# Order of scores, weighted sums and key means on TensorE in a 16-pair attention stage, with four exponential buffers in place of six

## The chip, the cores and the metric

The kernel runs on one core of a Trainium2 chip. The metric is the device time of one execution in microseconds. Before the change it took 2618.08 us (median of three runs, 2617.34 to 2618.87). The core's engines run side by side and meet through semaphores: TensorE (PE, matmuls; PEld is its loading of weights), VectorE (DVE), ScalarE (ACT), GpSimd (POOL), and SyncE (SP), which starts most DMAs.

## The reference, cut to what matters

The program is two transformer layers on 2 x 2048 tokens of 256 channels: linear attention, a mixture of 8 experts, a full softmax attention, and a second mixture of experts. The change touches only the softmax attention of the second layer, 16 heads of 16 channels over each batch of 2048 tokens:

```python
q = proj_h(v @ Wq.T)
k = proj_h(v @ Wk.T)
vv = jnp.transpose((v @ Wv.T).reshape(B, T, h, dh), (0, 2, 1, 3))
sc = (-jnp.einsum('bhqi,bhki->bhqk', q[..., :1], k[..., :1]) + jnp.einsum('bhqc,bhkc->bhqk', q[..., 1:], k[..., 1:])) / dh ** 0.5
at = jax.nn.softmax(sc, axis=-1)
out = jnp.einsum('bhqk,bhkc->bhqc', at, vv)
```

## The kernel before, in words

Function `attention` works through 16 pairs `p` of heads (8 pairs of heads in each of 2 batches). In a pair there are `ST` = 32 steps. A step takes one tile of 128 keys (`kt = step // 2`) and one half of the 2048 queries, 1024 of them for each of the two heads. In the trace a step is made of these pieces:

- **S0 and S1**, `scores(p, step, 0)` and `scores(p, step, 1)` (L1561): the products of 128 keys with 512 queries, for both heads, one matmul each. The two heads' matmuls sit in the upper and the lower 64 rows of the array and run together. Each of the two calls fills one of the two buffers of `psS` (128 x 1024) and first waits (`raised`) until ACT has read what that buffer held one step before.
- **E0 and E1** (L1661): ACT's exponentials, one of 128 x 1024 for each buffer of `psS`, written to `pexp`. A step has two, the stage 1024. The code counts them by `u = (p * ST + step) * 2 + n`.
- **W**, `weigh(p, step)` (L1575): 4 matmuls (128 x 32 weights, 512 columns, float32, each of them two instructions in the trace) which multiply a step's exponentials by the values and accumulate in `psO`, in one of its two halves `y = step % 2`. It waits until both exponentials of its own step are written.
- **M**, `means(q, n)` (L1588): one matmul of the queries of a later pair with sums over groups of 4 keys, whose maximum DVE takes (L1675). It serves the shift of that pair's exponentials. 474 of the 512 steps have one: the last pair and the last 6 steps of the pair before have none. An M waits until DVE has reduced the M before it.

In four steps of a pair TensorE also turns something: the finished outputs of the pair before (`turn_out`, L1620, 4 transposes, in steps 3 and 5), and the shift of the next pair (`turn_shift`, L1612, 16 transposes, in steps 27 and 29). DVE copies `psO` out at the end of a pair (`take_out`, L1713), divides, and once in a pair sums the keys (`sum_keys`, L1670, at step 10).

The order of each engine's work is written out by hand in the four blocks of `attention`. TensorE takes its queue in this order, and a wait stops all behind it. Before the change one step on it is: S0 of this step, W of the step two before, S1 of this step, M. `pexp` has 6 buffers (three steps), and ACT may write a buffer once W has read it (`weighed`, which starts at 6 so that the first six buffers are free).

Of the kernel before, what the change touches and what calls it, by code (L numbers as in the profile page):

```python
# [23 lines left out]
P = 128  # L24
# [13 lines left out]
BANK = 512  # L38
# [1430 lines left out]
def attention(nc, k):  # L1469
# [17 lines left out]
    AHEAD = 6  # L1487
    TURNS = (ST - 5, ST - 3)
    with Stage(nc, "at") as s:
        pexp = s.sb("pexp", [P, 6, UN])  # L1490
        vst = s.sb("vst", [P, 2, 2, KT16, VW])
        ksumT = s.sb("ksumT", [P, 2, TS // GM], BF16)
        mx = s.sb("mx", [P, ST])
# [38 lines left out]
        with nc.Block() as block:  # L1532

            @block.gpsimd
            def _(pool):
                def take_v(p):
                    pool.tensor_copy(vst[:, p % 2, :, :, 0:D],  # L1537
                                     batch(p)[:, :, p % HPAIR * 2 * D:(p % HPAIR + 1) * 2 * D].rearrange("p t (h d) -> p h t d", h=2)
                                     ).then_inc(v_ready, 1)

                pool.memset(vst[:, :, :, :, :], 0.0).then_inc(start, 1)
                pool.wait_ge(start, 1)
                pool.memset(vst[:, :, :, :, D:D + 1], 1.0).then_inc(start, 1)
                pool.wait_ge(start, 2)
                take_v(0)
                take_v(1)
                for p in range(2, NPAIR):

                    pool.wait_ge(weighed, 6 + (p - 1) * ST * 2)
                    take_v(p)  # L1550

            @block.tensor
            def _(pe):
                def scores(p, step, n):
                    kt, c = step // 2, (step % 2) * 2 + n
                    u = (p * ST + step) * 2 + n

                    pe.wait_ge(raised, u + 1)
                    for hh in range(2):
                        r = slice(hh * HR, (hh + 1) * HR)  # L1560
                        mm = pe.matmul(psS[:, n, hh * BANK:(hh + 1) * BANK], keys(k.KT, p)[r, kt * P:(kt + 1) * P],  # L1561
                                       keys(k.QT, p)[r, c * BANK:(c + 1) * BANK], start=True, stop=True)
                    mm.then_inc(scored, 1)

                def weigh(p, step):
                    kt, y = step // 2, step % 2

                    pe.wait_ge(raised, (p * ST + step) * 2 + 4)
                    if kt == 0:
                        if p:  # L1570
                            pe.wait_ge(o_out, 2 * (p - 1) + y + 1)
                        pe.wait_ge(v_ready, p + 1)
                    for g in range(4):
                        n, hh = g // 2, g % 2
                        mm = pe.matmul(psO[g * VW:(g + 1) * VW, y, :], vst[:, p % 2, hh, kt, :],  # L1575
                                       pexp[:, (p * ST + step) % 3 * 2 + n, hh * BANK:(hh + 1) * BANK],
                                       start=(kt == 0), stop=(kt == KT16 - 1))
                    mm.then_inc(weighed, 2)

                def means(p, n):  # L1580
                    if n == 0:
                        pe.wait_ge(k_ready, p + 1)
                    if p * ST + n:

                        pe.wait_ge(reduced, p * ST + n)
                    hh, t = n % 2, n // 2
                    r = slice(hh * HR, (hh + 1) * HR)
                    pe.matmul(psM[:, :], keys(k.QT, p)[r, t * P:(t + 1) * P], ksumT[r, p % 2, :],  # L1588
                              start=True, stop=True).then_inc(maxed, 1)

                def first_means(p, t):
                    at = p * KT16 + t
                    if t == 0:
                        pe.wait_ge(k_ready, p + 1)
                    if at >= 3:

                        pe.wait_ge(reduced, 2 * (at - 3) + 2)
                    for hh in range(2):
                        r = slice(hh * HR, (hh + 1) * HR)
                        pe.matmul(early(at)[:, hh, :], keys(k.QT, p)[r, t * P:(t + 1) * P], ksumT[r, p % 2, :],  # L1600
                                  start=True, stop=True).then_inc(maxed, 1)

                def turn_shift(p, half):
                    pe.wait_ge(shifted, p + 1)
                    use = x_use["shift", p, half]
                    if use:
                        pe.wait_ge(x_free, use)
                    view = psX[:, :].bitcast(F16)
                    for hh in range(2):
                        row = hh * HR + ROW  # L1610
                        for n in range(KT16 // 2):
                            mm = pe.transpose(view[row:row + 1, n * P:(n + 1) * P],  # L1612
                                              shift[:, (half * (KT16 // 2) + n) * 2 + hh, :], k.identh[:, :])
                    mm.then_inc(x_turned, 1)

                def turn_out(p, y):
                    pe.wait_ge(o_out, 2 * p + y + 1)
                    pe.wait_ge(x_free, x_use["out", p, y])
                    for c in range(4):
                        mm = pe.transpose(psX[:, c * P:(c + 1) * P], oT[:, y, c * P:(c + 1) * P], k.ident[:, :])  # L1620
                    mm.then_inc(x_turned, 1)

                pe.wait_ge(start, 2)
                for t in range(KT16):
                    first_means(0, t)
                for t in range(AHEAD // 2):
                    first_means(1, t)
                for half in range(2):
                    turn_shift(0, half)

                pe.wait_ge(reduced, ST + AHEAD)
                for p in range(NPAIR):
                    pe.wait_ge(q_ready, 4 * (p + 1))
                    for step in range(ST):
                        scores(p, step, 0)
                        if step >= 2:
                            weigh(p, step - 2)
                        elif p:
                            weigh(p - 1, ST - 2 + step)
                        scores(p, step, 1)  # L1640
                        q, n = mean_at(p, step)
                        if q < NPAIR:
                            means(q, n)
                        if step in (3, 5) and p:
                            turn_out(p - 1, step // 4)
                        if step in TURNS and p + 1 < NPAIR:
                            turn_shift(p + 1, TURNS.index(step))
                weigh(NPAIR - 1, ST - 2)
                weigh(NPAIR - 1, ST - 1)
                for y in range(2):  # L1650
                    turn_out(NPAIR - 1, y)

            @block.scalar
            def _(act):
                act.sem_inc(raised, 2)

                for u in range(NPAIR * ST * 2):
                    act.wait_ge(scored, u + 1)

                    act.wait_ge(weighed, u + 1)  # L1660
                    act.activation(pexp[:, u % 6, :], psS[:, u % 2, :], ACT.Exp,  # L1661
                                   scale=D ** -0.5 / (QS * QS)).then_inc(raised, 1)

            @block.vector
            def _(dve):
                dve.sem_inc(weighed, 6)

                def sum_keys(p):
                    with nc.allow_low_precision(reason="the shift need not be exact"):
# [37 lines left out]

                def take_out(p, y):

                    dve.wait_ge(weighed, 6 + (p * ST + ST - 2 + y + 1) * 2)  # L1710
                    if p:
                        dve.wait_ge(x_turned, x_use["out", p - 1, y] + 1)
                    dve.tensor_copy(oT[:, y, :], psO[:, y, :]).then_inc(o_out, 1)  # L1713
# [22 lines left out]
                put_shift(0, 1)  # L1736
                for p in range(NPAIR):
                    for step in range(ST):
                        if step == 1 and p:
                            take_out(p - 1, 0)  # L1740
                            take_out(p - 1, 1)
                        q, n = mean_at(p, step)
                        if q < NPAIR:
                            reduce(q, n)
                            if n == ST - 1:
                                make_shift(q)
                        if step == 10 and p + 2 < NPAIR:
                            sum_keys(p + 2)
                        if step in (3, 5) and p:
                            divide(p - 1, step // 4)  # L1750
                        if step in TURNS and p + 1 < NPAIR:
                            put_shift(p + 1, TURNS.index(step))
# [447 lines left out]
```

## Time and profile before

| | us |
|---|---|
| median of three runs | 2618.08 |
| the profiled execution | 2617.34 |
| its span in the trace | 2615.5 |
| the attention stage, from the first exponential to the last weighted sum | 803 to 1799.5 |
| ACT busy in the stage | 968.06 |
| PE busy in the stage | 985.10 |

The span is cut into 40 slices of 65 us each in the page; the stage is slices 13 to 28. The rows that matter are in the section of rows below: first the stage as a whole, then single steps, where the start of each instruction can be read. In the timeline neighbouring instructions of one kind are merged: `x4` on an ACT row is four exponentials, the first of which begins at the row's start; the last one lasts 1.02 us, so that the spacing of their starts is (length - 1.02) / (count - 1). An idle time in brackets is that of the engine just before the row, with the one that ended it.

### The profile page before, as it was taken

What the parts mean: (1) busy time and instruction counts of PE and PEld (TensorE: products, weight loads), DVE (VectorE), ACT (ScalarE), POOL (GpSimd) and SP (SyncE); (2) the same over time, 40 slices, a digit from 0 to 9 for tenths busy, and PEclk for the clock granted to TensorE, in tenths of its full rate; (3) what the DMA queues carried; (4) which work ended last, traced back from release to release, by engine and by line L of the source; (5) the groups of instructions that cost most, each with busy time, mean ns of one, the idle gap of its engine ahead of it and who ended that gap; (6) DMA issues with size and microseconds to landing.
All of it is one profiled execution on the core that took longest, in us unless ns stands there. A gap on an engine that the chain in (4) does not pass through costs nothing. (4 is left out here: it accounts for less than half of the span.)

```text
span 2615.5 us, 41239 instructions
## 1 busy us (share of the span) xinstructions
PE 2241.7 (86%) x12824; PEld 1058.3 (40%) x12825; DVE 1267.7 (48%) x2731; ACT 1490.9 (57%) x2463; POOL 383.2 (15%) x628
## 2 busy tenths in 40 slices
PE   4995799922978999999999999999157999999993
PEld 3783555511651222222222222224124666666662
DVE  5566422254885444444444444421465444444444
ACT  2212433213766999999999999997643222222220
POOL 0030366640000000000000000000001222222220
PEclk9998899965998999999999999999678999999996
DMA  5001122253100000000000000003353444434445
GB/s 179 1 1 65 33 79 78 74 187 124 36 14 1 1 1 1 1 1 1 1 1 1 1 1 1 1 1 102 93 169 103 122 121 118 120 118 118 120 116 210
DMA packets 106610, 164.39 MB, mean 63 GB/s; under 512 B 9592, under 2 KB 82032, under 8 KB 106480
## 3 DMA queue, kind: packets, MB, share of 16 engines
q1 hardware_dynamic: 91696, 121.24, 15.1%
q0 software_dynamic: 13632, 37.24, 4.3%
q10 hardware_dynamic: 1152, 4.19, 0.4%
q8 instruction: 79, 1.29, 0.2%
q14 instruction: 51, 0.42, 0.0%
HBM read 123.06 MB, written 39.58 MB: 62 GB/s over the span
## 5 line engine op out<-in xcount | busy, mean ns | idle before, releaser
L1661 ACT ACTIVATE at_pexp<-at_psS 128x1024 f32<-128x1024 f32 x1024 | 968.1, 1023 | 59.9 <-PE at_psS L1561 56.9
L1675 DVE TENSOR_REDUCE at_mx<-at_psM 128x1 f32<-128x512 f32 x474 | 327.5, 691 | 478.4 <-PE at_psM L1588 478.4
L1575 PE MATMUL at_psO<-at_pexp,at_vst 128*32 128x512 f32 x4096 | 546.5, 606 | 0.1
L1561 PE MATMUL at_psS<-l1c_QT,l1c_KT 64*128 64x512 f16 x2048 | 404.3, 387 | 12.2 <-ACT at_pexp L1661 6.1
L1561 PEld LDWEIGHTS at_psS<-l1c_QT,l1c_KT 64*128 64x128 f16 x2048 | 100.7, 93 | 616.7 <-ACT at_pexp L1661 555.7
L1988 PE MATMUL ex_psH<-wide_wgu,ex_xT 128*128 x852 | 339.7, 549 | 0.1
L2032 ACT ACTIVATE ex_sg<-ex_bias 128x228 f32<-128x228 f32 x213 | 83.7, 393 | 287.9 <-DVE ex_bias L2058 287.9
L2058 DVE TENSOR_TENSOR ex_bias<-ex_psH,ex_bias 128x456 f32<-128x456 f32 x213 | 134.7, 633 | 198.5 <-PE ex_psH L1988 197.3
L1988 PEld LDWEIGHTS ex_psH<-wide_wgu,ex_xT 128*128 128x128 f32 x852 | 157.4, 191 | 138.1 <-issue 138.0
L1005 POOL DMA_INDIRECT expert_rows<-ex_y,ex_odx x142 | 140.4, 989 | 397.8 <-issue 281.4
L2011 PE MATMUL ex_psY<-wide_w2b,ex_hT 114*128 (+1 forms) x852 | 196.0, 380 | 0.7 <-DVE ex_y L2077 0.7
L1588 PE MATMUL at_psM<-at_ksumT,l1c_QT 64*128 64x512 bf16 x474 | 179.2, 378 | 0.6
L2011 PEld LDWEIGHTS ex_psY<-wide_w2b,ex_hT 114*128 114x128 f32 (+1 forms) x852 | 156.5, 190 | 19.6 <-issue 1.3
L999 POOL DMA_INDIRECT ex_xg<-normed,ex_idx x142 | 139.6, 983 | 112.0 <-POOL ex_odx L990 97.6
L1055 PE MATMUL ex_psH<-l_w,ex_xT 128*128 x284 | 141.9, 623 | 5.3 <-issue 1.1
L1537 POOL COPY at_vst<-wide_x 128x512 f32<-128x512 f32 x16 | 9.7, 608 | 898.7 <-PE at_psO L1575 898.6
L1575 PEld LDWEIGHTS at_psO<-at_pexp,at_vst 128*32 128x32 f32 x4096 | 80.9, 108 | 130.1 <-issue 121.6
L266 PE MATMUL w_ps<-top_ident,w_raw 128*128 128x128 f32 x128 | 23.3, 333 | 116.3 <-DMA w_raw<-in_L_attn_Wq 90.6
L1116 DVE TENSOR_SCALAR ex_y<-ex_psY,top_wgt 128x256 f32<-128x256 f32 x71 | 34.3, 484 | 176.8 <-DMA expert_rows<-ex_y,ex_odx 94.9
L2024 ACT ACTIVATE ex_xT<-ex_psX 128x256 f32<-128x256 f32 x71 | 27.2, 383 | 157.5 <-PE ex_psX L1977 157.5
L1093 ACT ACTIVATE ex_hT<-ex_psG 128x256 f32<-128x256 f32 x71 | 27.2, 383 | 132.1 <-PE ex_psG L1064 132.1
L985 POOL CAST ex_idx<-top_tok 128x1 uint32 (+1 forms) x142 | 28.6, 201 | 427.4 <-POOLq L74 304.1
(335 smaller groups left out, 2696.0 us busy)
## 6 DMA issues: line engine op xcount, KB each, us to landing
ex_bias<-in_L_ffn_bg SPq DMA_DIRECT2D x71, 342.0 KB, 4.7
ex_bias<-in_L_ffn_b SPq DMA_DIRECT2D x71, 342.0 KB, 5.1
normed<-rt_area SPq DMA_DIRECT2D x16, 512.0 KB, 2.6
lm_y<-expert_rows SPq DMA_DIRECT2D x16, 512.0 KB
cb_y<-expert_rows SPq DMA_DIRECT2D x16, 512.0 KB, 9.6
w_raw<-in_L_ffn_w SPq DMA_DIRECT2D x24, 256.0 KB, 4.2
wide_wgu<-in_L_ffn_Wg SPq DMA_DIRECT2D x8, 684.0 KB
wide_wgu<-in_L_ffn_W SPq DMA_DIRECT2D x8, 684.0 KB
```

The lines of the kernel that those rows point to most:

```text
L999: pool.indirect_dma_start(xg[:, g, :], None, k.xn_d, bass.IndirectOffsetOnAxis(idx[:, g, :], 0)).then_inc(got[g], 16)
L1005: pool.indirect_dma_start(k.y_d, bass.IndirectOffsetOnAxis(odx[:, j, :], 0), y[:, j, :], None).then_inc(put[j], 16)
L1055: mm = pe.matmul(psH[:, j, :], xT[:, j, kk, :], k.w13[:, ds(e, 1), kk, :].rearrange("p a c -> p (a c)"), start=(kk == 0), stop=(kk == KC - 1))
L1561: mm = pe.matmul(psS[:, n, hh * BANK:(hh + 1) * BANK], keys(k.KT, p)[r, kt * P:(kt + 1) * P], keys(k.QT, p)[r, c * BANK:(c + 1) * BANK], s ...
L1575: mm = pe.matmul(psO[g * VW:(g + 1) * VW, y, :], vst[:, p % 2, hh, kt, :], pexp[:, (p * ST + step) % 3 * 2 + n, hh * BANK:(hh + 1) * BANK] ...
L1588: pe.matmul(psM[:, :], keys(k.QT, p)[r, t * P:(t + 1) * P], ksumT[r, p % 2, :], start=True, stop=True).then_inc(maxed, 1)
L1661: act.activation(pexp[:, u % 6, :], psS[:, u % 2, :], ACT.Exp, scale=D ** -0.5 / (QS * QS)).then_inc(raised, 1)
L1675: dve.tensor_reduce(mx[:, n:n + 1], psM[:, :], AX.X, ALU.max).then_inc(reduced, 1)
L1988: mm = pe.matmul(psH[:, n, 0:G2].rearrange("p (n c) -> p n c", n=2), xT[:, j, kk, :], k.wgu[:, ds(e, 1), kk, :, n * HW:(n + 1) * HW].rearr ...
L2011: mm = pe.matmul(psY[:, 0:C], hT[0:rows, j, g, :], k.w2b[0:rows, ds(e, 1), g, :].rearrange("p a c -> p (a c)"), start=(g == 0), stop=(g == ...
L2032: act.activation(sg[:, n, :], bias[:, st.slot(1, BR), n, 0, :], ACT.Silu).then_inc(gated, 1)
L2058: dve.tensor_tensor(hb, psH[:, n, 0:G2].rearrange("p (n c) -> p n c", n=2), hb, ALU.add).then_inc(added, 1)
```

## The change

Three things change together, all of them in `attention`. TensorE's step is put in another order: S0 and S1 of this step follow each other, then W of the step before (not of the one two before), then M and the turnings. `pexp` has 4 buffers in place of 6, and the counts that start at 6 start at 4. On DVE the copies out of `psO` stand in step 0 of the next pair and no longer in step 1, since the last W of a pair now stands in step 0.

```diff
-        pexp = s.sb("pexp", [P, 6, UN])
+        pexp = s.sb("pexp", [P, 4, UN])
...
-                    pool.wait_ge(weighed, 6 + (p - 1) * ST * 2)
+                    pool.wait_ge(weighed, 4 + (p - 1) * ST * 2)
...
-                                       pexp[:, (p * ST + step) % 3 * 2 + n, hh * BANK:(hh + 1) * BANK],
+                                       pexp[:, y * 2 + n, hh * BANK:(hh + 1) * BANK],
...
                     for step in range(ST):
                         scores(p, step, 0)
-                        if step >= 2:
-                            weigh(p, step - 2)
+                        scores(p, step, 1)
+                        if step:
+                            weigh(p, step - 1)
                         elif p:
-                            weigh(p - 1, ST - 2 + step)
-                        scores(p, step, 1)
+                            weigh(p - 1, ST - 1)
                         q, n = mean_at(p, step)
...
-                weigh(NPAIR - 1, ST - 2)
                 weigh(NPAIR - 1, ST - 1)
...
-                    act.activation(pexp[:, u % 6, :], psS[:, u % 2, :], ACT.Exp,
+                    act.activation(pexp[:, u % 4, :], psS[:, u % 2, :], ACT.Exp,
...
-                dve.sem_inc(weighed, 6)
+                dve.sem_inc(weighed, 4)
...
-                    dve.wait_ge(weighed, 6 + (p * ST + ST - 2 + y + 1) * 2)
+                    dve.wait_ge(weighed, 4 + (p * ST + ST - 2 + y + 1) * 2)
...
-                        if step == 1 and p:
+                        if step == 0 and p:
                             take_out(p - 1, 0)
                             take_out(p - 1, 1)
```

TensorE's instructions around the first turning of outputs, in pair 1, before the change. `at_psS` is written by the scores (two matmuls for a call), `at_psO` by W, `at_psM` by M, `at_psX` by the turning:

```order
L1561 MATMUL at_psS<-l1c_QT,l1c_KT 128x512 x2
L1575 MATMUL at_psO<-at_pexp,at_vst 32x512 x4
L1561 MATMUL at_psS<-l1c_QT,l1c_KT 128x512 x2
L1588 MATMUL at_psM<-at_ksumT,l1c_QT 128x512
L1620 MATMUL at_psX<-top_ident,at_oT 128x128 x4
L1561 MATMUL at_psS<-l1c_QT,l1c_KT 128x512 x2
L1575 MATMUL at_psO<-at_pexp,at_vst 32x512 x4
L1561 MATMUL at_psS<-l1c_QT,l1c_KT 128x512 x2
L1588 MATMUL at_psM<-at_ksumT,l1c_QT 128x512
```

The same place on TensorE after the change:

```order
L1561 MATMUL at_psS<-l1c_QT,l1c_KT 128x512 x4
L1575 MATMUL at_psO<-at_pexp,at_vst 32x512 x4
L1588 MATMUL at_psM<-at_ksumT,l1c_QT 128x512
L1620 MATMUL at_psX<-top_ident,at_oT 128x128 x4
L1561 MATMUL at_psS<-l1c_QT,l1c_KT 128x512 x4
L1575 MATMUL at_psO<-at_pexp,at_vst 32x512 x4
L1588 MATMUL at_psM<-at_ksumT,l1c_QT 128x512
```

The second call of scores has moved ahead of W, and M now follows W directly. No instruction is added or removed.

DVE's instructions at the change from pair 0 to pair 1, before (`at_mx` is written by the reductions of M, `at_oT` by `take_out`, `l1c_QT` by the copies of the shift):

```order
L1675 TENSOR_REDUCE at_mx<-at_psM 128x1 x2
L1703 COPY l1c_QT<-at_psX 1x1024 x2
L1675 TENSOR_REDUCE at_mx<-at_psM 128x1 x3
L1713 COPY at_oT<-at_psO 128x512 x2
L1675 TENSOR_REDUCE at_mx<-at_psM 128x1 x3
```

and after (its lines stand one higher in the changed file):

```order
L1674 TENSOR_REDUCE at_mx<-at_psM 128x1 x2
L1702 COPY l1c_QT<-at_psX 1x1024 x2
L1674 TENSOR_REDUCE at_mx<-at_psM 128x1 x2
L1712 COPY at_oT<-at_psO 128x512 x2
L1674 TENSOR_REDUCE at_mx<-at_psM 128x1 x4
```

The two copies out of `psO` have moved ahead of one reduction.

## Rows read from the trace of the kernel before

**Rows 1.** The page: busy tenths of PE in 40 slices.

```profile
PE   4995799922978999999999999999157999999993
```

**Rows 2.** Stage: length, PE, PEld, DVE, ACT, POOL busy (x), granted clock, DMA share, GB/s.

```profile
803.00:1799.50 996.50, 985.10 (x7214) 222.10 (x7214) 446.97 (x729) 968.06 (x1024) 8.52 (x14) 1.00 0.00 1
```

**Rows 3.** Groups of instructions, 803 to 1800 us: busy, mean ns | idle before, releaser.

```profile
L1661 ACT ACTIVATE at_pexp<-at_psS 128x1024 f32<-128x1024 f32 x1024 | 968.1, 1023 | 59.9 <-PE at_psS L1561 56.9
L1575 PE MATMUL at_psO<-at_pexp,at_vst 128*32 128x512 f32 x4096 | 546.5, 606 | 0.1
...
L1588 PE MATMUL at_psM<-at_ksumT,l1c_QT 64*128 64x512 bf16 x474 | 179.2, 378 | 0.6
```

**Rows 4.** Timeline of two usual steps, ACT's exponentials and PE's matmuls.

```profile
1400.04 3.85 ACT L1661 ACTIVATE at_pexp<-at_psS 128x1024 f32<-128x1024 f32 x4
...
1401.11 0.39 PE L1561 MATMUL at_psS<-l1c_QT,l1c_KT 64*128 64x512 f16 x2
...
1401.43 1.07 PE L1575 MATMUL at_psO<-at_pexp,at_vst 128*32 128x512 f32 x8
1401.87 2.01 ACT L1661 ACTIVATE at_pexp<-at_psS 128x1024 f32<-128x1024 f32 x2
1402.43 0.39 PE L1561 MATMUL at_psS<-l1c_QT,l1c_KT 64*128 64x512 f16 x2
...
1402.66 0.38 PE L1588 MATMUL at_psM<-at_ksumT,l1c_QT 64*128 64x512 bf16 x1
...
1402.94 0.39 PE L1561 MATMUL at_psS<-l1c_QT,l1c_KT 64*128 64x512 f16 x2
```

**Rows 5.** Busy time in these two steps, each from one S0 to the next.

```profile
1401.11:1402.94 1.83, 1.83 (x14) 0.37 (x15) 0.69 (x1) 1.83 (x3) 0.00 (x0) 1.00 0.05 9
1402.94:1404.85 1.91, 1.91 (x14) 0.36 (x15) 0.69 (x1) 1.91 (x3) 0.00 (x0) 1.00 0.00 0
```

**Rows 6.** Timeline of ACT over a pair, 1440 to 1504 us.

```profile
1440.86 40.42 ACT L1661 ACTIVATE at_pexp<-at_psS 128x1024 f32<-128x1024 f32 x43 [0.29 <-PE at_psS L1561]
...
1482.88 2.85 ACT L1661 ACTIVATE at_pexp<-at_psS 128x1024 f32<-128x1024 f32 x3 [0.30 <-PE at_psS L1561]
...
1503.28 40.42 ACT L1661 ACTIVATE at_pexp<-at_psS 128x1024 f32<-128x1024 f32 x43 [0.29 <-PE at_psS L1561]
```

**Rows 7.** Timeline around a change of pair, where S0 follows M at once.

```profile
1490.87 0.38 PE L1588 MATMUL at_psM<-at_ksumT,l1c_QT 64*128 64x512 bf16 x1
...
1491.07 0.39 PE L1561 MATMUL at_psS<-l1c_QT,l1c_KT 64*128 64x512 f16 x2
...
1491.89 1.32 DVE L1713 COPY at_oT<-at_psO 128x512 f32<-128x512 f32 x2
```

**Rows 8.** Timeline of PE at a turning of outputs.

```profile
1500.64 0.38 PE L1588 MATMUL at_psM<-at_ksumT,l1c_QT 64*128 64x512 bf16 x1
...
1501.53 0.39 PE L1561 MATMUL at_psS<-l1c_QT,l1c_KT 64*128 64x512 f16 x2
```

**Rows 9.** Timeline of PE at a turning of the shift.

```profile
1480.05 0.38 PE L1588 MATMUL at_psM<-at_ksumT,l1c_QT 64*128 64x512 bf16 x1
...
1481.13 0.39 PE L1561 MATMUL at_psS<-l1c_QT,l1c_KT 64*128 64x512 f16 x2
```

**Rows 10.** Busy time at the stage's start and in its last pair.

```profile
803.00:806.00 3.00, 2.40 (x10) 0.27 (x6) 0.69 (x1) 2.85 (x4) 0.00 (x0) 0.50 0.00 0
1738.89:1798.31 59.42, 54.93 (x394) 11.89 (x390) 2.87 (x8) 59.07 (x64) 0.00 (x0) 1.00 0.00 1
```

**Rows 11.** Timeline of PE at the stage's start.

```profile
806.59 1.93 PE L1575 MATMUL at_psO<-at_pexp,at_vst 128*32 128x512 f32 x8
808.46 0.61 PE L1561 MATMUL at_psS<-l1c_QT,l1c_KT 64*128 64x512 f16 x2
```

**Rows 12.** Timeline of DVE around the sum of keys.

```profile
1448.55 0.69 DVE L1675 TENSOR_REDUCE at_mx<-at_psM 128x1 f32<-128x512 f32 x1 [1.21 <-PE at_psM L1588]
1449.16 2.28 DVE L1670 TENSOR_REDUCE at_ksumT<-l1c_KT 128x512 bf16<-128x2048 f16 x1
```

## The prediction, written before the changed kernel was timed

> **What bounds the kernel now.** I read the views in this order: the page's slices, to find the stage that the change touches; the busy times of that stage; its groups of instructions, to see who waits for whom; then the timeline of a few steps. Slices 13 to 28 are the attention stage, with PE at 9 tenths or more in all but its edges [rows 1]. In it PE is busy 985 of 996.5 us, ACT 968, and DVE 447, at a granted clock of 1.00 [rows 2]. So two engines are each close to full and neither alone explains the length: 1024 exponentials start 996 / 1024 = 0.97 us apart, although three in a row take 2.85 us with 1.02 for the last, which is a spacing of (2.85 - 1.02) / 2 = 0.915 us where nothing holds them [rows 6]. The groups say that ACT's idle time ends with the scores [rows 3].
>
> The timeline tells why. An exponential E0 starts at 1400.04 and ends 1.02 us later, at 1401.06. S0 of the next step, which refills its buffer, starts at 1401.11, W at 1401.43, S1 at 1402.43, and the E1 that S1 feeds starts at 1402.86 (the row from 1401.87 is 2.01 long for two, so the second starts 2.01 - 1.02 = 0.99 in) [rows 4]. From E0 of one step to E1 of the next that is the chain 1.02 + 0.05 + 0.32 + 1.00 + 0.43 = 2.82 us, and three spacings of ACT would be only 2.75. The chain therefore binds: E0 to E1 of the next step 2.82, and then one spacing of 0.92 to the E0 behind it, together two steps. A step lasts (2.82 + 0.92) / 2 = 1.87 us, and the two measured ones are 1.83 and 1.91, mean 1.87 [rows 5]. M is not in this chain: it stands between S1 and the next S0, and that S0 waits for ACT anyway (M at 1402.66, S0 at 1402.94, 0.28 later, where 0.20 would do [rows 4, 7]; in the other of the two kinds of step 0.36).
>
> A pair lasts 1503.28 - 1440.86 = 62.42 us [rows 6]. Thirty-two steps of 1.87 are 59.9 (with 1.872); the other 2.5 us are the four turnings.
>
> **The change: the order of PE.** No instruction is added or taken away, so only the chain counts. Now S0 and S1 come first, S1 waits for E1 of the step before, and W and M follow it before the next S0 can be issued. The chain runs from E1: its end 1.02, the start of S1 0.05, to W 0.32, to M 1.00, to the next S0 0.20, and to E0 0.43. That is 3.02 us from E1 of a step to E0 of the second step after it. E1 follows E0 by one spacing, 0.915, since S1 is long done by then (it starts 0.05 after the end of E1 of the step before, thus is ready 1.50 after that E1's start, and is wanted after 3 or more). Two steps are 3.02 + 0.915 = 3.935, one is 1.967 us, 0.095 more than 1.872. What became worse is that M has come into the chain and that the buffer that W and M delay is the one wanted first; the deeper order hid both.
>
> Four of the five terms are read from rows of the same neighbours: E end to S, S to W and S to E in rows 4, M to S in rows 7. W directly followed by M does not occur before. The nearest row is W followed by S1, 1.00 [rows 4], a matmul with the same row tiling as M, and I take that. Below it, W's own streaming is the bound: eight instructions span 1.07 us, one lasts 0.61, so its second four start 0.46 after the first and the engine would be free after 2 x 0.46 = 0.91 [rows 3, 4]. This gives a chain of 2.93, a step of 1.92. Above, a further gap of 0.10, about what W already costs over its streaming, gives a step of 2.02.
>
> The lower end would need a change of tiling that costs nothing. The Trainium skill, "TensorEngine Tiling (Array Packing)", section Key Properties, says that changing the tiling mode drains the engine, and not so a change of tile alone. W uses 32 columns and all rows, S and M use 64 rows. By that rule W to M costs what W to S costs, and the new order still has two changes of mode in a step, as the old one; the 1.00 in the sum stands, and the 0.09 over streaming agrees with a drain.
>
> Steps with an M are 474 [rows 3]: 474 x 0.095 = +45 us. The 38 steps without one have the chain 1.02 + 0.05 + 0.32 + 1.00 + 0.43 = 2.82 as before, and change by nothing: in the last pair both orders are the same length (59.42 / 32 = 1.86 a step [rows 10]).
>
> **The turnings.** A turning stands between M and the next S0. From M to S0 it takes 1501.53 - 1500.64 = 0.89 us with the outputs [rows 8] and 1481.13 - 1480.05 = 1.08 with the shift [rows 9]; without it 0.20 would do. The four in a pair add 2 x 0.69 + 2 x 0.88 = 3.1 us. Before, some 0.08 to 0.16 of each lay in the idle time ahead of S0, and the pair showed 2.5. Now the place is in the chain and the whole 3.1 counts: +0.6 in each of 15 pairs, +9 us.
>
> **Buffers and DVE.** Four exponential buffers: ACT writes E0 of step s into the one that W of step s - 2 has read, and that W is issued in step s - 1 ahead of S0 of step s. It costs nothing as long as the score chain is later, which it is (W is done by the time M is issued, S0 comes after). The two copies of `take_out` last 1.32 us together [rows 7]. They now precede the reduction of the same step's M: the second waits for the pair's last W, which is 1.07 long [rows 4], and so ends some 1.1 + 0.7 after its start, and the reduction 0.7 later [rows 12], at about 2.5, where the next M is issued 1.00 + 1.97 = 2.97 after that W. The first W of the new pair needs only the first copy. Cost nothing; with that cover gone, a few tenths a pair. The sum of keys takes 2.28 us once a pair [rows 12]: the reduction of step 10 begins just behind its M of 0.38, the keys 0.61 behind that, and the reduction of step 11 after them, so that this ends at about 0.4 + 0.6 + 2.2 + 0.7 = 3.9 after M of step 10, and M of step 12 wants it after 2 x 1.97 = 3.94. Just hidden; bound 0 to 0.3 us in 14 pairs, 4 us.
>
> **The sum.** 45 + 9 = +54 us on the profiled execution, whose span is 2615.5 and whose time is 2617.34: 2671. That execution lies 0.7 us under the median of the runs, so I say 2672 us. With the bounds of W to M: a step of 1.92 gives 474 x 0.05 + 9 = +33, 2651; a step of 2.02 gives 474 x 0.145 + 9 = +78, 2696.
>
> **The rivals.**
>
> *Faster: ACT comes free.* Both scores now stand ahead of W, so ACT has two full buffers sooner, and its 0.915 could become the bound: a step of 1.83, 512 x 0.042 = -21 us, 2597. It decides once W, M and the issue of S0 fit so closely that the chain falls under three spacings, 2.75; it is 3.02, and even W's bare streaming leaves 2.93. What speaks for it: the row of ACT's idle time names the scores as releaser [rows 3]. 4%.
>
> *No change.* The order does not do what the code says, as M, which uses only half of the rows, hides beside W or S0. Then the chain is 3.02 - 0.20 = 2.82 and the step 1.87: 2618 to 2627 with the turnings. Against it: S0 begins 0.20 after M even where it is late [rows 7]. 5%.
>
> *DVE becomes late* at the copies and the sum of keys, and M with it, now inside the chain: up to 0.5 us at both places, 15 pairs, +15: 2687. 8%.
>
> *The clock falls.* PE now stands idle about 0.22 us in a step of 1.97 (the sum of its issue times is 0.23 + 0.32 + 1.00 + 0.20 = 1.75) where it was 0.12 of 1.87 (S0 or S1 to what follows 0.23 and 0.32 [rows 4]). At the stage's start the granted clock is 0.50, the level of 1.2 GHz [rows 10], and W to S takes 1.87 us there [rows 11]. A whole stage at it would have a chain of about 1.02 + 0.05 + 0.5 + 1.87 + 0.4 + 0.65 = 4.5 and a step of 2.7, +0.84 x 474 = about +400, 3020 us. In the traced stage PE has such gaps in every step at 1.00 throughout [rows 2, 10], so this has 2%. The Trainium skill, "TensorE: Matmul & The Clock Gate", section A second HAM failure mode: psum-queue depth-cycling, tells of a kernel whose short pauses between groups of matmuls made the clock go back and forth; no row of this stage shows it after its first microseconds.
>
> **How the numbers follow.** Forecast 81%, late DVE 8%, clock 2%, no change 5%, faster 4%. The range 2650 to 2695 takes the bounds of W to M and late DVE. A measurement of this kernel can tell 0.2%, 5 us. Slower holds the forecast, DVE, the clock and a little of the no-change case, 0.92; faster 0.03, same 0.05.
>
> **What would show it.** In the new trace the starts of two steps' E0 are 3.9 us apart, with ACT idle once in a step, ahead of E0 and after scores, and E1 at 0.915 behind E0. M starts 1.00 after W, S0 0.20 after M, and S1 0.05 after the end of E1. A pair is about 32 x 1.967 + 3.1 = 66.0 us, the last 59 to 60; stages ahead and behind keep their lengths. A W to M away from 1.00 would mis-size the sum; a step of 1.83, or S0 waiting for ACT, would make the mechanism wrong; waits of M for DVE at steps 0 to 2 or 12 would show the third rival.

## The result, and the profile after

The changed kernel takes 2675.84 us (median of 4 runs, 2674.59 to 2677.59), the kernel before in all its runs up to then 2618.47 us. The ratio is 1.0222 with a 95% interval of 1.0207 to 1.0235: slower by 57 us. Forecast were +54 us and 2672 us, in a range of 2650 to 2695.

The time went where it was looked for. The page's slices of the changed kernel (each is 67 us now) show the stage, and its busy time can be set against [rows 2]:

```profile
span 2677.6 us, 41239 instructions
...
PE   4995799904969999999999999998446999999993
...
803.00:1861.00 1058.00, 1004.12 (x7219) 217.63 (x7220) 448.80 (x730) 973.17 (x1024) 8.52 (x14) 1.00 0.00 1
```

PE's slices are full in the stage, as before [rows 1], and from 9 tenths no slice tells the loss. The window, which begins and ends a little outside the stage, is 61.5 us longer (1058 for 996.5), with the same mean granted clock of 1.00, the same number of exponentials, and ACT and DVE busy within 5 us of before. Here are the groups of the stage, as in [rows 3] (busy, mean ns of one | idle time before them), and under them the scores' row of the kernel before:

```profile
L1660 ACT ACTIVATE at_pexp<-at_psS 128x1024 f32<-128x1024 f32 x1024 | 973.2, 1023 | 114.2 <-PE at_psS L1561 102.3
L1575 PE MATMUL at_psO<-at_pexp,at_vst 128*32 128x512 f32 x4096 | 546.5, 606 | 0.4 <-ACT at_pexp L1660 0.4
L1561 PE MATMUL at_psS<-l1c_QT,l1c_KT 64*128 64x512 f16 x2048 | 466.9, 385 | 54.4 <-ACT at_pexp L1660 39.4 <-POOL at_vst L1537 2.8 <-issue 1.6
...
L1561 PE MATMUL at_psS<-l1c_QT,l1c_KT 64*128 64x512 f16 x2048 | 404.3, 387 | 12.2 <-ACT at_pexp L1661 6.1 <-issue 1.6
```

The work of an exponential has not changed (1023 ns), and busy and idle time of the exponentials together grew from 968.1 + 59.9 to 973.2 + 114.2, by 59.4 us. (Both idle times contain the 31.8 us in which ACT waits ahead of the stage's first exponential, so the sums are longer than the stage.) The two profiled executions differ by 62 us (2679.5 and 2617.3); the other 3 us lie outside the stage, and this execution is the longest of the changed kernel's. ACT's idle time is still ended by the scores. Note also the scores' own idle time on PE, 54 us for 12 before: PE, too, waits more, for ACT. Both engines have lost time to each other, which is how a chain through both looks in a table of groups.

In the timeline of the changed kernel the predicted chain can be followed term by term, as in [rows 4]:

```profile
1418.84 3.78 ACT L1660 ACTIVATE at_pexp<-at_psS 128x1024 f32<-128x1024 f32 x4 [0.18 <-PE at_psS L1561]
...
1420.84 0.39 PE L1561 MATMUL at_psS<-l1c_QT,l1c_KT 64*128 64x512 f16 x2 [0.20 <-ACT at_pexp L1660]
...
1421.16 1.07 PE L1575 MATMUL at_psO<-at_pexp,at_vst 128*32 128x512 f32 x8
...
1422.16 0.39 PE L1588 MATMUL at_psM<-at_ksumT,l1c_QT 64*128 64x512 bf16 x1
1422.16 0.91 PE L1561 MATMUL at_psS<-l1c_QT,l1c_KT 64*128 64x512 f16 x4
...
1422.80 2.87 ACT L1660 ACTIVATE at_pexp<-at_psS 128x1024 f32<-128x1024 f32 x3 [0.17 <-PE at_psS L1561]
```

Four exponentials start 0.92 apart from 1418.84: the second is an E1, from 1419.76 to 1420.78. S1 waits for its end and starts at 1420.84 (+0.06), W at 1421.16 (+0.32), M at 1422.16 (+1.00), and the E0 that the following S0 feeds starts at 1422.80 (+0.64, where 0.20 + 0.43 was said). From E1 to that E0 it is 3.04 us, forecast 3.02. Four exponentials, two steps, take 1422.80 - 1418.84 = 3.96 us, 1.98 a step for 1.872 before.

A pair is 1493.10 - 1426.74 = 66.36 us long, for 62.42 before [rows 6]; forecast were 66.0. The 0.86 to 1.05 us in the next rows are ACT's idle times at the turnings, 0.16 to 0.18 that of two usual steps:

```profile
1426.74 31.52 ACT L1660 ACTIVATE at_pexp<-at_psS 128x1024 f32<-128x1024 f32 x32 [0.16 <-PE at_psS L1561]
1459.22 3.77 ACT L1660 ACTIVATE at_pexp<-at_psS 128x1024 f32<-128x1024 f32 x4 [0.96 <-PE at_psS L1561]
1464.05 3.77 ACT L1660 ACTIVATE at_pexp<-at_psS 128x1024 f32<-128x1024 f32 x4 [1.05 <-PE at_psS L1561]
1468.00 3.78 ACT L1660 ACTIVATE at_pexp<-at_psS 128x1024 f32<-128x1024 f32 x4 [0.18 <-PE at_psS L1561]
1471.95 3.79 ACT L1660 ACTIVATE at_pexp<-at_psS 128x1024 f32<-128x1024 f32 x4 [0.17 <-PE at_psS L1561]
1476.60 3.77 ACT L1660 ACTIVATE at_pexp<-at_psS 128x1024 f32<-128x1024 f32 x4 [0.86 <-PE at_psS L1561]
1481.24 3.77 ACT L1660 ACTIVATE at_pexp<-at_psS 128x1024 f32<-128x1024 f32 x4 [0.88 <-PE at_psS L1561]
1485.20 3.78 ACT L1660 ACTIVATE at_pexp<-at_psS 128x1024 f32<-128x1024 f32 x4 [0.18 <-PE at_psS L1561]
1489.15 3.79 ACT L1660 ACTIVATE at_pexp<-at_psS 128x1024 f32<-128x1024 f32 x4 [0.17 <-PE at_psS L1561]
1493.10 31.52 ACT L1660 ACTIVATE at_pexp<-at_psS 128x1024 f32<-128x1024 f32 x32 [0.16 <-PE at_psS L1561]
```

The next pair begins at 1468.00. The rows on both sides of it have the usual 3.95 us for two steps: DVE's copies hold nothing up there.

### The profile page after: what moved, and what is told of

It reads as the page before. It is cut to its first block and busy times, and to the rows that moved or that the text cites. A ratio compares the mean times of both kernels' runs of the same rounds, so it can differ in the third digit from the quotient of the medians.

```text
span 2677.6 us, 41239 instructions
## 1 busy us (share of the span) xinstructions
PE 2261.3 (84%) x12824; PEld 1052.6 (39%) x12825; DVE 1267.9 (47%) x2731; ACT 1496.4 (56%) x2463; POOL 382.7 (14%) x628
## 5 line engine op out<-in xcount | busy, mean ns | idle before, releaser
L1660 ACT ACTIVATE at_pexp<-at_psS 128x1024 f32<-128x1024 f32 x1024 | 973.2, 1023 | 114.2 <-PE at_psS L1561 102.3
L1561 PE MATMUL at_psS<-l1c_QT,l1c_KT 64*128 64x512 f16 x2048 | 466.9, 385 | 54.4 <-ACT at_pexp L1660 39.4
L1588 PEld LDWEIGHTS at_psM<-at_ksumT,l1c_QT 64*128 64x128 f16 x474 | 43.7, 92 | 397.8 <-issue 236.8
```

Of the source, the lines that this page charges most:

```text
L1660: act.activation(pexp[:, u % 4, :], psS[:, u % 2, :], ACT.Exp, scale=D ** -0.5 / (QS * QS)).then_inc(raised, 1)
```

## The experiments

The change alters four things at once: the number of buffers, the distance of W to its exponentials, the place of M against the scores, and the place of DVE's copies. The theory puts the time down to the third alone, with the turnings behind M. Its rivals are the buffers or the distance (ACT waits for W, or W for ACT), and DVE. Eleven kernels tell them apart. All of them compute the whole of the reference. The kernel before took 2617.0 to 2618.0 us beside them, and ratios are to it.

| kernel | us | ratio, 95% interval | pair, us |
|---|---|---|---|
| before | 2618 | 1 | 62.4 |
| changed | 2675.8 | 1.0222 (1.0207 to 1.0235) | 66.4 |
| six_buffers | 2677.2 | 1.0227 (1.0210 to 1.0244) | 66.4 |
| m_mid | 2640.0 | 1.0083 (1.0067 to 1.0100) | 63.9 |
| turn_mid | 2662.9 | 1.0171 (1.0154 to 1.0188) | 65.2 |
| both_mid | 2629.7 | 1.0047 (1.0030 to 1.0064) | 63.4 |
| old_m_in | 2656.1 | 1.0149 (1.0131 to 1.0167) | 64.9 |
| old_4buf | 2954.8 | 1.1288 (1.1267 to 1.1308) | 83.3 |
| copy_late | 2686.9 | 1.0262 (1.0244 to 1.0281) | 67.1 |
| both_mid_red | 2615.2 | 0.9994 (0.9985 to 1.0003) | 62.3 |
| m_mid_red | 2627.1 | 1.0039 (1.0024 to 1.0054) | 62.9 |
| both_mid_split | 2615.3 | 0.9993 (0.9984 to 1.0002) | 62.2 |
| before_split | 2617.1 | 0.9999 (0.9990 to 1.0008) | 62.3 |

**six_buffers: the changed order, six buffers.**

```diff
-        pexp = s.sb("pexp", [P, 4, UN])
+        pexp = s.sb("pexp", [P, 6, UN])
...
-                dve.sem_inc(weighed, 4)
+                dve.sem_inc(weighed, 6)
```

(and the other counts and indices with them)

> The changed kernel with pexp back at 6 buffers and the counts back at 6; the order of TensorE stays the new one. Theory (M and the turnings stand in the chain from E1 of a step to E0 two steps later): the buffers play no part, 2676 us as the changed kernel, within 2, a pair of heads 66.35 us. Rival (ACT waits for W to free one of only 4 buffers): the 57 us go wholly or in part, down to 2618.

Measured: 2677.2 us, the changed kernel's time, and its long row of a pair is the changed kernel's to 0.01 us:

```profile
1427.24 31.51 ACT L1660 ACTIVATE at_pexp<-at_psS 128x1024 f32<-128x1024 f32 x32 [0.16 <-PE at_psS L1561]
```

In the new order the two buffers that went cost nothing.

**old_4buf: the order before, four buffers.** The counts and indices as in the changed kernel, TensorE's order and the distance of two steps as before.

> The kernel before with only pexp and its counts at 4; order and distance of W (two steps) stay. Theory: E0 of a step must wait for the end of W of the step two before, which TensorE starts only after S0 of this same step: 1.07 + 0.32 + 1.06 + 0.07 = 2.5 us a step, a pair near 81, 2618 + 300 = 2918 us. It shows what 4 buffers cost without the new order. Rival (4 buffers are enough in either order): 2618.

Measured: 2954.8 us, 337 us more than before, and more than the 300 expected. One period in its timeline:

```profile
1399.87 1.07 PE L1575 MATMUL at_psO<-at_pexp,at_vst 128*32 128x512 f32 x8
...
1401.06 1.94 ACT L1661 ACTIVATE at_pexp<-at_psS 128x1024 f32<-128x1024 f32 x2 [0.66 <-PE at_psO L1575]
...
1402.14 0.39 PE L1561 MATMUL at_psS<-l1c_QT,l1c_KT 64*128 64x512 f16 x2 [0.67 <-ACT at_pexp L1661]
...
1402.46 1.07 PE L1575 MATMUL at_psO<-at_pexp,at_vst 128*32 128x512 f32 x8
```

The releaser on ACT's row is now W (`at_psO`), no longer the scores: a wait for a buffer shows itself by another name than a wait for input. From W to E0 it is 1.19 us (expected 1.13), from E0 to the S0 that waits for its end 1.08, S0 to W 0.32: 2.59 us a step, where the sum was 2.52. The difference of 0.07 in 512 steps is 36 of the 37 us. So the four buffers are not free in themselves; they are free because the new order issues W before the S0 whose exponential needs the buffer.

**m_mid: the changed kernel, M between S0 and S1.**

```diff
                         scores(p, step, 0)
+                        q, n = mean_at(p, step)
+                        if q < NPAIR:
+                            means(q, n)
                         scores(p, step, 1)
...
-                        q, n = mean_at(p, step)
-                        if q < NPAIR:
-                            means(q, n)
```

> The changed kernel with M moved out of the chain: a step is S0, M, S1, W, turnings; 4 buffers, W one step behind. Theory: M's 0.2 us now lie in the time in which S1 waits for ACT; the chain from E1 to the second E0 after it is 1.02+0.05+0.32+1.00+0.43 = 2.82, a step 1.87 in place of 1.98, so 474 x 0.105 = 50 us less than the changed kernel; the turnings stay in the chain (their whole 3.1 us a pair). About 2623 us, a pair near 62.8. Rival (the shorter distance of W to its exponentials, or the 4 buffers, cost the time): stays at 2676. Rival (DVE late): stays near 2676 too, as DVE's work is the same.

Measured: 2640.0 us, 36 us under the changed kernel, where 50 were expected. Buffers and distance are as in the change, so neither can be the cause of these 36; but 14 are missing. The next kernel, which has the same fault, shows where.

**both_mid: M and the turnings between S0 and S1.** The order of a step is S0, M, turnings, S1, W.

> The changed kernel with M and the turnings between S0 and S1, then W; 4 buffers, W one step behind. Theory: the chain is that of the kernel before (2.82), the turnings have the same small idle time as there, so 2616 to 2620 us, a pair near 62.3: the whole difference of the change is undone with its 4 buffers and its distance kept. Rival (buffers or distance): stays at 2676 or between.

Measured: 2629.7 us, 10 more than the upper end of the expected and 12 more than the kernel before. Its timeline at a change of pair:

```profile
1118.89 0.69 DVE L1712 COPY at_oT<-at_psO 128x512 f32<-128x512 f32 x1 [1.14 <-PE at_psO L1575]
...
1119.50 0.68 DVE L1674 TENSOR_REDUCE at_mx<-at_psM 128x1 f32<-128x512 f32 x1
...
1120.23 0.09 PEld L1588 LDWEIGHTS at_psM<-at_ksumT,l1c_QT 64*128 64x128 f16 x1 [1.39 <-DVE at_mx L1674]
...
1120.24 0.39 PE L1588 MATMUL at_psM<-at_ksumT,l1c_QT 64*128 64x512 bf16 x1 [1.09 <-ACT at_pexp L1660]
...
1120.88 1.02 ACT L1660 ACTIVATE at_pexp<-at_psS 128x1024 f32<-128x1024 f32 x1 [0.67 <-PE at_psS L1561]
```

M of step 1 starts at 1120.24, when the reduction from 1119.50 has ended (+0.68, and 0.06). PE stands 1.09 us; that row names ACT, but an M has no wait for ACT, and the row of its own weight load names the reduction. In this order M comes 1.3 us or more earlier in the step, whereas the reduction of step 0 still stands behind two copies that wait for the last W. My expectation had left DVE's queue out. It was the third rival of the prediction, in a kernel that I had made myself.

**both_mid_red and m_mid_red: the reduction of step 0 ahead of the copies.**

```diff
-                        if step == 0 and p:
-                            take_out(p - 1, 0)
-                            take_out(p - 1, 1)
                         q, n = mean_at(p, step)
                         if q < NPAIR:
                             reduce(q, n)
                             if n == ST - 1:
                                 make_shift(q)
+                        if step == 0 and p:
+                            take_out(p - 1, 0)
+                            take_out(p - 1, 1)
```

> The kernel with M and the turnings between S0 and S1 (it took 2629.7 us), and on DVE the reduction of step 0 now ahead of the two copies out of psO instead of behind them. Theory: in that kernel's trace M of step 1 waited for the reduction behind the copies, 1.1 us in each of 14 pairs; with the reduction first the wait goes, a pair is 63.35 - 1.1 = 62.3 us, 14 x 1.1 = 15 us less, 2614 to 2618 us, level with the kernel before. Rival (the shorter distance of W or the 4 buffers cost the 12 us over the kernel before): stays at 2630.

Measured: 2615.2 us, 14.5 less. The ratio to the kernel before is 0.9994 (0.9985 to 1.0003), no difference that could be measured. This kernel has the change's four buffers and its distance of one step, and none of its 57 us. Its long ACT row is that of [rows 6], 40.42 us for 43 exponentials:

```profile
1315.72 40.42 ACT L1660 ACTIVATE at_pexp<-at_psS 128x1024 f32<-128x1024 f32 x43 [0.29 <-PE at_psS L1561]
...
1357.73 2.85 ACT L1660 ACTIVATE at_pexp<-at_psS 128x1024 f32<-128x1024 f32 x3 [0.29 <-PE at_psS L1561]
```

> The kernel with only M between S0 and S1 (2640.0 us), with the same change on DVE. Theory: the same 1.1 us go, a pair 62.8 in place of 63.9, 2640 - 15 = 2625 us; what is left over the kernel before is the turnings at full price, 0.5 us in 15 pairs. Rival (M's move itself gives back less than 50 us): stays at 2640.

Measured: 2627.1 us. With DVE out of the way, moving M gives back 2675.8 - 2627.1 = 49 us of the change, the 50 of the theory. The changed kernel itself was not run with the reduction first. In its trace M starts 1.00 us after W in 471 of the 473 places where it follows W (the other two lie at the stage's start, at 808.67 and 811.18), so that there is no wait of M that an earlier reduction could end. Between this kernel and both_mid_red the turnings cost their full price: a pair lasts 62.87 us and not 62.33, 15 x 0.54 = 8 us of the 12 between the medians. The other 4 do not show in the stage's pairs.

**turn_mid: the changed kernel, only the turnings between S0 and S1.**

> The changed kernel with only the four turnings of a pair moved, between S0 and S1; M stays behind W. Theory: the place ahead of S1 is the one with idle time (about 0.22 us in a step) and outside the chain, so that a turning of 0.69 or 0.88 us costs about a half; pair 66.35 - 1.6 = 64.7, 15 pairs, 2676 - 24 = 2652 us. Rival (turnings cost the same wherever they stand): 2676.

Measured: 2662.9 us, 13 less than the changed kernel and not 24. A pair lasts 1.1 us less and not 1.6; that is 15 x 1.1 = 17 us in the profiled executions, and 13 between the medians. ACT's idle times at the output turnings are 0.49 and 0.42 us for 0.86 and 0.88:

```profile
1400.17 3.77 ACT L1660 ACTIVATE at_pexp<-at_psS 128x1024 f32<-128x1024 f32 x4 [0.49 <-PE at_psS L1561]
1404.36 3.77 ACT L1660 ACTIVATE at_pexp<-at_psS 128x1024 f32<-128x1024 f32 x4 [0.42 <-PE at_psS L1561]
```

These two fell by 0.4 each, as much as expected. The shift's turnings did not:

```profile
1416.21 31.68 ACT L1660 ACTIVATE at_pexp<-at_psS 128x1024 f32<-128x1024 f32 x32 [0.16 <-PE at_psS L1561]
1448.39 2.85 ACT L1660 ACTIVATE at_pexp<-at_psS 128x1024 f32<-128x1024 f32 x3 [0.50 <-PE at_psS L1561]
1451.71 1.02 ACT L1660 ACTIVATE at_pexp<-at_psS 128x1024 f32<-128x1024 f32 x1 [0.47 <-PE at_psS L1561]
1453.23 3.77 ACT L1660 ACTIVATE at_pexp<-at_psS 128x1024 f32<-128x1024 f32 x4 [0.50 <-PE at_psS L1561]
```

The stretch over the first of them, 1416.21 to 1448.39, is 32.18 us long, where the changed kernel has 32.48 (1426.74 to 1459.22): 0.3 gained. The stretch over the second, 1448.39 to 1453.23, is 4.84 long, where the changed kernel has 4.83: nothing gained. The timeline at the second turning, here of an earlier pair, shows why:

```profile
1318.41 1.41 DVE L1702 COPY l1c_QT<-at_psX 1x1024 f16<-1x1024 f16 x2
...
1319.02 0.60 PE L1561 MATMUL at_psS<-l1c_QT,l1c_KT 64*128 64x512 f16 x2
...
1320.03 0.83 PE L1612 MATMUL at_psX<-top_identh,at_shift 128*1 128x128 f16 x16 [0.41 <-DVEq L1705]
```

The turning writes `psX`, which DVE still reads until 1318.41 + 1.41 = 1319.82, copying out the first turning. PE waits for it (`x_free`) and starts at 1320.03. That is 0.79 us after the start of the second head's scores (1319.24); two steps earlier the first turning starts 0.31 after them (1315.18 and 1314.87). So 0.48 us are lost in each of 15 pairs, 7 us, which is what is missing between 24 and 17. In the changed kernel the same turning stands behind W and M, later in the step, and PE has no idle time ahead of it. So the place of a turning matters, which the rival denied, and the move brought the second one too early for DVE. The "about a half" of the expectation was itself not worked out from rows.

**old_m_in: the kernel before, M between W and S1.** Six buffers and the distance of two steps; only M moves.

```diff
+                        q, n = mean_at(p, step)
+                        if q < NPAIR:
+                            means(q, n)
                         scores(p, step, 1)
-                        q, n = mean_at(p, step)
-                        if q < NPAIR:
-                            means(q, n)
```

> The kernel before (6 buffers, W two steps behind) with only M moved, to the place between W and S1; turnings stay behind S1. Theory: M enters the old chain from E0 to E1 of the next step, which becomes 2.82 + 0.20 = 3.02; a step 1.97, 474 x 0.10 = +47 us, less 13 to 15 because the turnings now stand where there is idle time: 2618 + 33 = 2651 us, a pair near 64.5. Rival (the change's cost comes from the distance or the buffers): 2618.

Measured: 2656.1 us, +38 for an expected +33. Its chain, from the row of four exponentials to the S0 that waits for the second of them:

```profile
1400.59 3.77 ACT L1661 ACTIVATE at_pexp<-at_psS 128x1024 f32<-128x1024 f32 x4 [0.41 <-PE at_psS L1561]
...
1402.58 0.39 PE L1561 MATMUL at_psS<-l1c_QT,l1c_KT 64*128 64x512 f16 x2 [0.29 <-ACT at_pexp L1661]
1402.90 1.06 PE L1575 MATMUL at_psO<-at_pexp,at_vst 128*32 128x512 f32 x8
1403.90 0.39 PE L1588 MATMUL at_psM<-at_ksumT,l1c_QT 64*128 64x512 bf16 x1
```

The second exponential ends at 1402.53; then S, W and M follow at +0.05, +0.32 and +1.00, as in the changed kernel. The same slowing is produced in the old kernel with nothing but M's place. That is the strongest sign for the cause: the move out of the chain takes it away (m_mid_red), and the move into it brings it about (old_m_in), each with the buffers and the distance held.

**copy_late: the changed kernel, DVE's copies back in step 1.**

> The changed kernel with only DVE's copies out of psO back in step 1, behind the reduction of step 0. Theory: the first W of a pair, now in step 1, waits for the first copy, which ends about 2.75 us after the start of the last W where that W is wanted after 1.98: +0.8 us in each of 15 pairs, 2676 + 12 = 2688 us, a pair 67.1. It prices the cover that the moved copies give. Rival (the copies' place costs nothing): 2676. Rival (DVE late at step 0 in the changed kernel): less than 2676.

Measured: 2686.9 us, +11 for an expected +12. The timeline at a change of pair:

```profile
1006.20 0.69 DVE L1674 TENSOR_REDUCE at_mx<-at_psM 128x1 f32<-128x512 f32 x1 [1.14 <-PE at_psM L1588]
...
1006.81 1.28 DVE L1712 COPY at_oT<-at_psO 128x512 f32<-128x512 f32 x2
1007.59 1.06 PE L1575 MATMUL at_psO<-at_pexp,at_vst 128*32 128x512 f32 x8 [0.63 <-ACT at_pexp L1660]
```

The first copy ends at 1006.81 + 0.69 = 1007.50 and W starts at 1007.59. The row puts its 0.63 us down to ACT, but the exponential that W needs had ended when S1 started at 1006.58; what ended last was the copy. DVE's line in the change is thus no ornament: without it the new order costs another 11 us.

**both_mid_split and before_split: the sum of keys in two halves.** `sum_keys` at step 10 becomes a reduction of half the keys at step 10 and of the other half at step 12.

> The kernel both_mid_red, and the sum of keys of a pair (2.28 us on DVE at step 10) in two halves at steps 10 and 12. Theory: the reduction of step 11 is no longer late for M of step 12, which takes the two small stalls of ACT there (0.13 and 0.10 us in the kernel before), 0.2 us in each of 14 pairs: 3 us under both_mid_red, about 2612 to 2615 us. Rival (M has other slack there): no difference.

Measured: 2615.3 us, as both_mid_red (2615.2).

> The kernel before with only the sum of keys in two halves at steps 10 and 12. Theory: the stalls of 0.13 and 0.10 us of each pair near step 13 go, 14 x 0.2 = 3 us, 2615 us. Rival: no difference, 2618.

Measured: 2617.1 us, ratio 0.9999 (0.9990 to 1.0008). In both a pair got shorter by 0.1 to 0.15 us, not by 0.2, and 14 times that is 1.4 to 2 us, under what the runs can tell. No kernel was found that beats the one before; both_mid_red equals it with 4 buffers for 6, which is 2 x 1024 x 4 bytes = 8 KB less in each partition.

## Why the prediction was right or wrong, point by point

- **What bounds the kernel.** Right: a chain from an exponential over scores, W and scores to the next, neither engine alone. The equality of both_mid_red with the kernel before, and the slowing of old_m_in, follow from it.
- **The chain of the new order.** Right in all its members; forecast 3.02, measured 3.04. W followed by M takes 1.00 in the timeline, the value taken from W followed by S1. Its lower bound, 0.91, which would need a change of tiling that costs nothing, is not what happened; so the rule of the Trainium skill, "TensorEngine Tiling (Array Packing)", section Key Properties, that such a change drains the engine, agrees with the trace.
- **A step.** Forecast 1.967, measured 1.98. This term was mis-sized: 474 x 0.095 = 45 us became 474 x 0.108 = 51. Most of the miss, 0.01, is half of the chain's 0.02; the rest is that I took 0.915 for the spacing from E0 to E1 where 0.92 stands. The rows of two steps are 3.95 or 3.96 us long, so that the step is known to 0.005 only, and 2 us between this term and the next cannot be told apart.
- **The turnings.** Forecast 3.1 a pair. Measured 66.36 - 32 x 1.98 = 3.0 for 2.5 before: 15 x 0.5 = 8 us, where 9 were said. m_mid_red against both_mid_red prices the same place at 8 us by their pairs, 12 by their medians.
- **The steps without M.** Their length is right: in the last pair of the changed kernel 52 exponentials in a row give a spacing of (48.73 - 1.02) / 51 = 0.935 us, a step of 1.87:

```profile
1811.12 48.73 ACT L1660 ACTIVATE at_pexp<-at_psS 128x1024 f32<-128x1024 f32 x52 [0.56 <-PE at_psS L1561]
```

  The reading that was given for it was not: the 59.42 us of [rows 10] end where the last exponential starts, so they hold 63 spacings and two output turnings and are no 32 steps. The same stretch is 60.1 us now, where 59 to 60 was said.
- **The sum.** 51 + 8 = 59 us for the 59.4 of the stage; 54 were forecast and 57 measured between the medians.
- **Buffers at nothing.** Right in the new order (six_buffers), and old_4buf shows what their cover is worth: 337 us.
- **DVE at nothing.** Right in the changed kernel: M keeps its 1.00 us behind W (471 of 473 places, those behind the copies and the sum of keys among them), and the steps at the change of pair take the usual 3.95 us for two. The bounds given for it, a few tenths a pair when the cover goes, were too small: copy_late loses 0.7 us and both_mid 1.0 us a pair. The two kernels need a different cover each, since they want the copies early or the reduction early. turn_mid shows a third place, `psX`, 0.48 us a pair, which neither the prediction nor the expectation named.
- **What would show it.** One sign was wrong. I said that ACT would be idle once in a step, with E1 0.915 behind E0; it is idle once in two steps in the stretch shown, for 0.17 to 0.18 us in the rows (0.27 in the spacing of the starts, 1.19 for 0.92). The chain runs from E1 to an E0 two steps later, so that even and odd steps have chains of their own, and a turning delays one of them more than the other. The mean, and with it the sum, is the same. S0 0.20 behind M holds for the second of its two matmuls only (below).
- **The rivals.** *ACT comes free* needed a chain under 2.75, and it was 3.04. *No change* needed M to hide beside the scores; half of it does (below), and it does not help. *The clock falls*: it did not. As before, the stage begins at a granted 0.50 and reaches 1.00 within its first 9 us, and from 812 to 1861 us the mean is 1.00, though PE is idle 54 us ahead of the scores. The Trainium skill, "TensorE: Matmul & The Clock Gate", section A second HAM failure mode: psum-queue depth-cycling, describes short pauses between groups of matmuls which make the clock go back and forth; with those of this stage, 0.20 us long in the timeline above, it stayed at 1.00. *DVE becomes late* was nothing in the changed kernel, and cost 15, 11 and 7 us in three of the experiments (both_mid, copy_late, turn_mid).

## What to carry to other kernels

When two engines hand buffers to each other, write the chain from one release to the next with the start times of a single step, and ask of every instruction whether it stands in that chain or in the idle time beside it; here one small matmul in a step (0.20 us of issue, 474 times) cost 50 us by its place alone, and the busy times hardly moved. Depth was not what the old order bought: with M and the turnings between the two scores, and DVE's reduction ahead of its copies, one step of distance and four buffers do as well as two steps and six. And a move on one engine changes what the queue of another must have ready: look there before counting the gain.

## What the runs showed of the hardware that was not expected

- M and one of the two scores behind it start in the same moment (both rows at 1422.16 above); the other score starts 0.2 us later. M takes one half of the array's rows and each of the two scores one half; that the score in the half that M leaves free is the early one is my reading and was not tested. E0 starts 0.64 us after M, 0.42 after the later of the two, and the cost of M in the chain is the same 0.2.
- W followed by M takes as long as W followed by scores, 1.00 us, although M fills only half of the rows.
- The idle time of an instruction with one wait can be put down to the wrong engine: an M and a W that both waited for DVE have ACT as releaser on their matmul rows, whose signal had come before. For M in both_mid the row of the weight load ahead of it had the right one, but that is no rule: in the changed kernel M's weight loads have 161 us of idle time put down to DVE, though M starts 1.00 us after W in all but two places. The start times decide.

```profile
L1588 PEld LDWEIGHTS at_psM<-at_ksumT,l1c_QT 64*128 64x128 f16 x474 | 43.7, 92 | 397.8 <-issue 236.8 <-DVE at_mx L1674 161.0
```
